# Causal mask of one head pair applied to its probabilities by VectorE instead of to its scores by TensorE

**Profiler page.** One profiled execution on the slowest core, in us unless ns is written; L12 is line 12 of the kernel. 1 busy time (PEld: TensorE's weight loads), 2 busy tenths in 40 slices (PEclk: granted clock), 3 DMA queues, 4 the chain that ended last, 5 costly groups with the idle time before them and its releaser, 6 DMA issues.

```text
span 87.5 us, 1391 instructions; the slowest of 8 cores (86.1 to 87.5 us)
## 1 busy us (share of the span) xinstructions
PE 75.8 (87%) x498; PEld 56.4 (64%) x498; DVE 68.2 (78%) x151; ACT 52.6 (60%) x91; POOL 30.3 (35%) x43
## 2 busy tenths in 40 slices
PE   3990989999599998999999997999999999999400
PEld 1340979999378766673466445854888879999300
DVE  4626793889977899999999936779996959991990
ACT  5031662316999999999659559765894309218130
POOL 7930169410026599999699200000000000000000
PEclk9999999999999999999999999999999999999998
DMA  1939999989999999998300000000000000000003
GB/s 14 255 85 334 346 271 344 341 307 345 307 333 330 354 338 366 330 385 288 141 0 0 0 0 7 0 0 0 0 0 0 0 0 0 7 0 0 0 0 120
DMA packets 2742, 13.01 MB, mean 149 GB/s; under 512 B 304, under 2 KB 816, under 8 KB 1712
## 3 DMA queue, kind: packets, MB, share of 16 engines
q1 hardware_dynamic: 2592, 12.80, 46.5%
q10 hardware_dynamic: 144, 0.13, 0.4%
HBM read 12.66 MB, written 0.26 MB: 148 GB/s over the span
## 4 chain that ended last, share of the span: by engine, by line
PE 61%; DVE 21%; DMA 6%; ACT 4%; issue 3%; SPq 1%; DVEq 0%
PE ps L1010 17%; PE ps L900 7%; PE ps L777 7%; DMA x<-x 6%; PE ps L918 6%; PE ps L1026 5%; DVE mx L630 4%; PE ps L772 4%; PE ps L870 4%; PE ps L940 3%; PE ps L820 2%; PE ps L906 2%; PE ps L969 2%; DVE rope_sum L590 2%; DVE kT L603 1%
## 5 line engine op out<-in xcount | busy, mean ns | idle before, releaser
L372 POOL TENSOR_TENSOR gul<-gu_raw,guh 128x256 fp32r<-128x256 f32 x24 | 20.3, 881 | 10.4 <-ACT guh L409 8.5
L630 DVE TENSOR_REDUCE mx<-ps 128x1 f32<-128x512 f32 (+3 forms) x24 | 13.1, 593 | 1.5 <-PE ps L878 1.3
L475 ACT ACTIVATE probs<-ps 128x384 f32<-128x384 f32 (+1 forms) x24 | 11.5, 533 | 2.3 <-PE ps L906 2.1
L900 PE MATMUL ps<-qT,kT 128*128 128x256 f32 (+2 forms) x32 | 10.9, 392 | 0.0
L870 PE MATMUL ps<-kT,qT 128*128 128x512 f32 (+2 forms) x24 | 9.0, 396 | 0.7 <-ACT qT L423 0.7
L820 PE MATMUL ps<-warm 128*128 128x512 bf16 x23 | 7.4, 470 | 1.3 <-POOL warm L334 1.3
L900 PEld LDWEIGHTS ps<-qT,kT 128*128 128x128 f32 x32 | 5.4, 190 | 3.4 <-ACT probs L475 2.3
L647 DVE TENSOR_TENSOR wdl<-wd_raw,wdh 128x1536 fp32r<-128x1536 f32 (+1 forms) x4 | 6.9, 1723 | 0.1
L1010 PE MATMUL ps<-gul,x2h 128*128 128x512 f32 (+1 forms) x24 | 6.9, 368 | 0.0
L380 ACT ACTIVATE sd<-mv,epsc 128x1 f32<-128x1 f32 x8 | 2.2, 290 | 7.4 <-DVE mv L549 7.4
L409 ACT ACTIVATE guh<-gu_raw 128x1024 fp32r<-128x1024 f32 x6 | 6.3, 1055 | 0.0
(11 more groups left out here) (122 smaller groups left out, 178.9 us busy)
## 6 DMA issues: line engine op xcount, KB each, us to landing
gu_raw<-gu SPq DMA_DIRECT2D x4, 1024.0 KB, 16.8
wd_raw<-wd SPq DMA_DIRECT2D x1, 2816.0 KB, 16.2
gu_raw<-gu SPq DMA_DIRECT2D x1, 1408.0 KB, 26.7
x<-x SPq DMA_DIRECT2D x4, 256.0 KB, 6.1
wq<-wq SPq DMA_DIRECT2D x1, 1024.0 KB, 9.6
wo_raw<-wo SPq DMA_DIRECT2D x1, 1024.0 KB, 23.1
wk<-wk SPq DMA_DIRECT2D x1, 256.0 KB, 5.8
own<-own SPq DMA_DIRECT2D x1, 256.0 KB, 9.7
```

The lines of the kernel that those rows point to most:

```text
L372: ins = pool.tensor_tensor(lo[:, cols], raw[:, cols], hi[:, cols], ALU.subtract)
L475: act.activation(probs[half][:, 2 * pair + e, o:end], ps[:, S_BANK[n % len(S_BANK)], 0:end - o], ACT.Exp, scale=float(SCALE)).then_inc(exp ...
L630: dve.tensor_reduce(mx[j][:, qb, heads[0]:heads[-1] + 1], bank(max_bank(u))[:, 0:(qb + 1) * P * len(heads)].rearrange("p (e n) -> p e n", ...
L900: pe.matmul(dst, kT[:, j, e, kb * P:(kb + 1) * P], src, start=(kb < TB - 1), stop=False, skip_group_check=True)
```

**Old kernel.**

- time, median of 3 runs: 89.96 us (89.04 to 91.37)
- profiled execution, time: 89.69 us
- its span on the slowest core (core 2): 87.5 us (86.1 to 87.5 on the eight)
- PE busy: 75.8 us, 87%
- DVE busy: 68.2 us, 78%
- ACT busy: 52.6 us, 60%
- POOL busy: 30.3 us, 35%
- chain that ended last: PE 61%, DVE 21%, DMA 6%, ACT 4%, issue 3%
- score mask products L906: 24, mean 248 ns
- DMA: 13.01 MB, almost nothing in flight from slice 21 of 40 until the output

**Reference program.**

```python
def reference(x, Wq, Wk, Wv, Wo, w_gate, w_up, w_down):      # x: (2, 512, 512)
    x = x + layernorm(attention(layernorm(x), Wq, Wk, Wv, Wo))
    return x + layernorm(ffn(layernorm(x), w_gate, w_up, w_down))

def attention(h, Wq, Wk, Wv, Wo):     # 32 query heads of 16, 8 key/value heads, rope
    scores = einsum('bkgqd,bkvd->bkgqv', q, k) / sqrt(16)
    scores = where(causal, scores, finfo(float32).min)
    return (softmax(scores) @ v).reshape(...) @ Wo.T

def ffn(h, w_gate, w_up, w_down):     # 512 -> 1376 -> 512
    inter = silu(h / 128 @ w_gate.T) * (h / 128 @ w_up.T)
    q = trunc(clip(inter * 128, -128, 127)).astype(int8)
    return trunc(clip(q @ w_down.T * 128, -128, 127)).astype(int8)
```

**Patch.** Six of the 24 score mask products, those of the third pair (j = 2), are gone; the last score product of a step now signals ScalarE. A new table tile of 128x128 holds 3e38 where a key is allowed and 0 where it isn't. After the exponentials VectorE takes the minimum of this tile and each diagonal block of the pair's probabilities, for both heads at once: four instructions of 128x256, in place. The V steps of the second half wait for them. VectorE's split of the down weight's first piece is spread between these four; the low part of its last piece (`wd3`, two blocks of 512) goes to GpSimd in four pieces of 256, begun after the second LayerNorm. The table load grows by 64 KB.

```diff
--- before.py
+++ after.py
@@ -53,13 +53,15 @@
 IN_SCALE = 128.0
 OUT_SCALE = 128.0
 NEG = -1.0e38
+BIG = 3.0e38
+CAPPED = 2
 PIECE = 256
 CUT = -8192
 SIGN = -2147483648
 HALF_LESS = 0.5 - 2.0 ** -12
 HALF_BITS = int(np.array([HALF_LESS], np.float32).view(np.int32)[0])
 SCALE = 1.0 / np.sqrt(HD)
-T_COSK, T_SINK, T_COSQ, T_SINQ, T_MASK, T_EYE, T_END = np.cumsum([0, TB * HD, TB * HD, HD, HD, P, P]).tolist()
+T_COSK, T_SINK, T_COSQ, T_SINQ, T_MASK, T_CAP, T_EYE, T_END = np.cumsum([0, TB * HD, TB * HD, HD, HD, P, P, P]).tolist()
 
 
 ROPE = [("K", 0), ("K", 1), ("Q", 0), ("Q", 1)]
@@ -230,7 +232,7 @@
         max_split, mt_psum, mt_copied = sem("max_split"), sem("mt_psum"), sem("mt_copied")
         score_psum, exp_done = sem("score_psum"), sem("exp_done")
         pv_psum, pv_copied, pvt_psum = sem("pv_psum"), sem("pv_copied"), sem("pvt_psum")
-        o_ready = sem("o_ready")
+        probs_capped, o_ready = sem("probs_capped"), sem("o_ready")
         ot_psum, ot_copied = sem("ot_psum"), [sem(f"ot_copied{i}") for i in range(2)]
         w_hi = {w: sem(f"{w}_hi") for w in GU + WD_SPLIT}
         w_lo = {w: sem(f"{w}_lo") for w in GU + WD_SPLIT}
@@ -344,7 +346,7 @@
             pool.wait_ge(eye_loaded, 16)
             pool.tensor_copy(identb[:, :], identf).then_inc(masks_ready, 1)
             pool.wait_ge(tab_loaded, 16)
-            pool.tensor_copy(maskb[:, :], tab[:, T_MASK:T_EYE]).then_inc(masks_ready, 1)
+            pool.tensor_copy(maskb[:, :], tab[:, T_MASK:T_CAP]).then_inc(masks_ready, 1)
 
             for t in range(TB):
                 pool.wait_ge(xn_ready[t], 1)
@@ -371,6 +373,15 @@
                     cols = slice(o, o + PIECE)
                     ins = pool.tensor_tensor(lo[:, cols], raw[:, cols], hi[:, cols], ALU.subtract)
                 ins.then_inc(w_lo[name], 1)
+
+            raw, hi, lo = weight("wd3")
+            pool.wait_ge(scale_ready, 1)
+            pool.wait_ge(w_hi["wd3"], 1)
+            for blk in range(raw.shape[1]):
+                for o in range(0, D, PIECE):
+                    cols = slice(o, o + PIECE)
+                    ins = pool.tensor_tensor(lo[:, blk, cols], raw[:, blk, cols], hi[:, blk, cols], ALU.subtract)
+            ins.then_inc(w_lo["wd3"], 1)
 
 
         @block.scalar
@@ -646,10 +657,17 @@
                 dve.wait_ge(w_hi[name], 1)
                 dve.tensor_tensor(lo, raw, hi, ALU.subtract).then_inc(w_lo[name], 1)
 
-            def split(name):
+            def high(name):
                 dve.wait_ge(load_of(name), 16)
                 dve.tensor_copy(weight(name)[1], weight(name)[0]).then_inc(w_hi[name], 1)
-                low(name)
+
+            def cap_probs(kb):
+
+                half, pair = divmod(CAPPED, 2)
+                dve.wait_ge(exp_done, CAPPED * SU + 2 * min(kb, 2) + 2)
+                p = probs_of(half, kb)[:, 2 * pair:2 * pair + 2, 0:P]
+                dve.tensor_tensor(p, p, tab[:, T_CAP:T_EYE].unsqueeze(1).broadcast_to([P, 2, P]),
+                                  ALU.min).then_inc(probs_capped, 1)
 
             def copy_oT(half, part):
                 dve.wait_ge(ot_psum, half + 1)
@@ -657,10 +675,17 @@
                 dve.tensor_copy(dst, src).then_inc(ot_copied[half], 1)
 
             for name in GU_MID:
-                split(name)
+                high(name)
+                low(name)
+            cap_probs(0)
+            high("wd0")
+            cap_probs(1)
+            low("wd0")
+            cap_probs(2)
+            cap_probs(3)
             for half in range(2):
-                split(("wd0", "wd3")[half])
                 if half:
+                    high("wd3")
                     copy_oT(0, 1)
                 t4 = bank(O_BANK[half]).rearrange("p (b e d) -> p b e d", b=TB, d=2 * HD)
                 dve.wait_ge(pvt_psum, half + 1)
@@ -897,11 +922,15 @@
                     dst, src = blocks(k, TB)[:, 0:TB - kb, :], blocks_of(qT[:, j, kb * P:S])
                     if kb == TB - 1:
                         dst, src = blocks(k, TB)[:, 2:4, :], src.broadcast_to([P, 2, P])
-                    pe.matmul(dst, kT[:, j, e, kb * P:(kb + 1) * P], src, start=(kb < TB - 1), stop=False,
-                              skip_group_check=True)
+                    ins = pe.matmul(dst, kT[:, j, e, kb * P:(kb + 1) * P], src, start=(kb < TB - 1),
+                                    stop=(j == CAPPED and kb == PARTS[part][-1]), skip_group_check=True)
+                if j == CAPPED:
+                    ins.then_inc(score_psum, 1)
 
             def score_mask(j, i):
 
+                if j == CAPPED:
+                    return
                 k, n = S_BANK[(j * SU + i) % len(S_BANK)], len(PARTS[i // 2])
                 pe.matmul(blocks(k, TB)[:, 0:2 * n - 1:2, :], maskb[:, :],
                           identb[:, :].unsqueeze(1).broadcast_to([P, n, P]), start=False, stop=True,
@@ -910,6 +939,8 @@
             def times_v(half, kb):
 
                 pe.wait_ge(exp_done, (2 * half + 1) * SU + 2 * min(kb, 2) + 2)
+                if half == CAPPED // 2:
+                    pe.wait_ge(probs_capped, kb + 1)
                 if kb == 0:
 
                     pe.wait_ge(*((pv_copied, 1) if half else (v_copied, TB)))
@@ -1079,7 +1110,8 @@
     own = SHARE * np.arange(QB) + c
     cosq, sinq = rope_tables((np.arange(TB)[:, None] * P + own[None, :]).ravel())
     mask = np.where(np.tile(own, G)[:, None] >= inside[None, :], 0.0, NEG)
-    return np.concatenate([cosk, sink, cosq, sinq, mask, np.eye(P)], axis=1).astype(np.float32)
+    cap = np.where(mask.T == 0.0, BIG, 0.0)
+    return np.concatenate([cosk, sink, cosq, sinq, mask, cap, np.eye(P)], axis=1).astype(np.float32)
 
 
 def kernel(L0_attn_hidden_states, L0_attn_Wq, L0_attn_Wk, L0_attn_Wv, L0_attn_Wo, L0_ffn_w_gate,
```

**Predicted.** TensorE was taken to bound 34 to 47.5 us; of at most 0.54 us of masks removed, 0.35 was taken as gain, with added work off the path, counted from 89.96 us: 89.6 us predicted, range 88.7 to 90.5.

**After the run.** Change in run time: -0.38%.

| | before | after |
|---|---|---|
| median | 89.38 us (20 runs) | 88.98 us (20 runs) |
| ratio after to before | | 0.9962, 95% interval 0.9946 to 0.9978 |
| profiled execution | 89.69 us | 89.07 us |
| span of the slowest core | 87.5 us (core 2) | 87.1 us (core 4) |

The kernel is faster by a little: 0.0038 x 89.38 = 0.34 us, between 0.20 and 0.48 us. The time before was taken again beside that of after, in more runs; its median is 89.38 us, not the 89.96 us of three runs. The ratio leaves out the executions in which some cores ran at a lower clock, so it is not exactly 88.98 / 89.38.

The account below looks back on a forecast made before the run.

Parts of the forecast that it names:

- The bound and the removed work: Third pair's scores, 34 to 47.5 us: TensorE bounds; four single masks at 0.07 us, two double at 0.13, 0.54 at most.
- The part that doesn't arrive: After the last transposes of maxima: ScalarE is tighter, so the two double masks, 0.13 us each, buy little.
- What follows: Copy, transposes, division and projection behind the stage: all move up by as much as its end, taken as 0.35 us.
- The size: Gain of the whole change: 0.35 us taken, between 0.28 and at most 0.54 us.
- the floor of the estimate: Least gain, from the four single masks before the last transposes of maxima: 4 x 0.07 = 0.28 us.
- The added work off the path: Minima 1.5 us in VectorE's 2.6 free, GpSimd's low part 3.5, table load some 0.2: all said to lie off the path.
- The hand-over: VectorE before its copy at 52.55 us: 1.22 us of low part given to GpSimd makes room for the minima.
- The way to the other side: Second half's V steps wait 1.5 us for late minima, kernel takes 91.1 us; no chance of its own given.

**Why the prediction was right, and where its sizes were off.**

- **The bound and the removed work.** It was said that TensorE bounds the stretch, that a mask of one block adds 0.07 us and one of two blocks 0.13, and that the six are worth 0.54 us at most (the second double one is 0.12 us in the chain, so 0.53). Removing the four single masks is the main cause of the measured 0.34 us (0.20 to 0.48): they gave 0.28 us, which is 4 x 0.07. It is read in the stage that runs from TensorE's first scores of the third pair to its transposes of the activations after the first LayerNorm, which fell from 19.77 to 19.49 us. With only the single masks off TensorE this stage took 19.50 us, with only the double ones off 19.76, with none off 19.76.
- **The part that doesn't arrive.** It was said that the double masks buy little, since ScalarE is the tighter engine behind the last transposes of the row maxima. They bought nothing: TensorE got 0.20 us of idle time in their place. The wait named was the queue of the output copy and the exponentials; the one that comes first is ScalarE's copy of the maxima itself, which the last pair's scores need, and ScalarE's queue sets the steps after it. From the transposes of the maxima to the transposes of the first half's output it is 2.77 us with or without masks. With the transposes of the maxima and their copy moved one score step ahead, the stage fell from 19.49 to 19.16 us in the changed kernel and from 19.77 to 19.51 us in the kernel before.
- **What follows.** It was said that everything behind moves up by as much. It did: from the second half's last products with V to the end of the stage it took 9.37 us before and 9.36 after, and from there to the end 27.77 and 27.78 us.
- **The size.** 0.35 us was taken; the stage gave 0.28, the floor of the estimate, and the ratio 0.34 us. The difference of 0.06 us between stage and ratio is inside the interval and isn't explained, so that 0.35 and 0.34 are so near is in part luck. The predicted 89.6 us is 0.6 us above the measured 88.98 because it was counted from a median of three runs, 89.96; the median of 20 was 89.38. The range of 88.7 to 90.5 us holds this 89.38 too, so it would have held a change that did nothing; what tests the mechanism is the stage.
- **The added work off the path.** With all masks kept and everything else of the change in place, the stage took 19.76 us and what follows it 27.77, as before. So this held for the minima and the low part on GpSimd; the larger table load, put at 0.2 us and said to be hidden, lies ahead of the stage and wasn't measured apart. The sizes didn't hold. Four minima were put at 1.5 us and took 0.94 + 0.95 + 0.74 = 2.6 us, all of the 2.6 us that were said to be free. They were priced by a division, 0.37 us each, which reads one input from PSUM and had only the end of a GpSimd piece beside it; the minima read both inputs from SBUF, and the first two ran beside GpSimd. Part came back: VectorE's low part of the first piece of the down weight now runs when GpSimd has finished, 1.75 us in place of 2.17, and VectorE kept 0.73 us of idle time. The first division slipped by 1.65 us against the third pair's first scores (1.4 had been said) and still ended 0.6 us before the transposes that need it. GpSimd's four pieces were put at 3.5 us and took 5.4 us, up to 67.3 us; they are read after 78 us.
- **The hand-over.** Giving the low part of the last piece of the down weight to GpSimd was counted as room for the minima, and it was needed: with it back on VectorE the stage took 19.68 us, 0.19 us of the 0.28 lost.
- **The way to the other side**, products with V that wait for late minima, didn't happen: in the changed kernel (core 4) the last two minima ended at 49.83 us, and the three steps with V that need the last three minima begin at 49.98 us, released by nothing of VectorE.

**What to carry to other kernels.**

An instruction that the chain of waits lists is worth its length only up to the next wait of its engine. Look at the engine that is next to it in that stretch: where an instruction of the other engine starts the moment its predecessor ends, two paths end together, and what is taken off one turns into idle time. Such a tie is read by counting from a common landmark in both traces; here the eight cores agreed to 0.02 us from such a landmark, where 20 whole times left 0.14 us either way. Price work that is added to VectorE by rows with inputs in the same memory and with GpSimd running as well, not by a quiet one.

**What the runs showed of the hardware.**

In these traces VectorE and GpSimd slow each other when both work in SBUF. The same minimum of 128x256 took 0.95 us while GpSimd subtracted and 0.41 us when it was done. One kernel shows both: in the changed kernel with the earlier copy, GpSimd's last piece ended at 46.19 us; VectorE's timeline on core 2:

```profile
43.95 0.95 DVE L669 TENSOR_TENSOR probs<-probs,tab 128x256 f32<-128x256 f32 x1
...
46.92 0.41 DVE L669 TENSOR_TENSOR probs<-probs,tab 128x256 f32<-128x256 f32 x1
```

Behind the second LayerNorm it is seen both ways. VectorE, kernel after, core 4:

```profile
61.79 4.93 DVE L658 TENSOR_TENSOR gul<-gu_raw,guh_late 128x704 fp32r<-128x704 f32 x4
```

Kernel before, core 2:

```profile
62.22 1.68 DVE L647 TENSOR_TENSOR gul<-gu_raw,guh_late 128x704 fp32r<-128x704 f32 x2
...
64.06 1.70 DVE L647 TENSOR_TENSOR gul<-gu_raw,guh_late 128x704 fp32r<-128x704 f32 x2 [0.15 <-ACT guh_late L409]
...
66.60 0.88 DVE L724 SCALAR_TENSOR_TENSOR f_y<-ps,rstd,f_y 128x256 f32<-128x256 f32 x2 [0.84 <-PE ps L1010]
```

The four low parts of 128x704 take 4.93 us beside GpSimd's four pieces, 1.68 + 1.70 us without them, and GpSimd's pieces take 1369 ns in place of a median of 738 for the 24 earlier ones on that core. The 1.5 us cost nothing: VectorE had 0.84 us of idle time before its next instruction, on a product that TensorE makes, and the result of that one has some 2 us to spare before TensorE reads it.

The Trainium skill, "SBUF — State Buffer", section "SBUF: two separate sides", says that the two engines share one pair of ports as an exclusive lock, which whoever starts first holds for the whole instruction, and which a VectorE instruction in a two-port mode, or with two SBUF inputs against a GpSimd instruction that reads SBUF, takes too. The traces agree for the minimum and the low part, which have two SBUF inputs. The high-part copy of 128x1536 has one, and it waits as well; whether it runs in such a mode no run here shows. Changed kernel with the earlier copy, core 2, where GpSimd's piece starts 0.01 us ahead:

```profile
45.46 0.73 POOL L374 TENSOR_TENSOR gul<-gu_raw,guh 128x256 fp32r<-128x256 f32 x1
...
45.47 1.53 DVE L662 CAST wdh<-wd_raw 128x1536 fp32r<-128x1536 f32 x1 [0.57 <-DMA wd_raw<-wd]
```

And core 7 of the same run, where GpSimd has finished:

```profile
46.06 0.96 DVE L662 CAST wdh<-wd_raw 128x1536 fp32r<-128x1536 f32 x1 [1.63 <-DMA wd_raw<-wd]
```

The piece that came first took its usual 0.73 us, and the copy ended 0.81 us behind it, where it takes 0.96 us alone. The low parts say the same: beside GpSimd the second and fourth start 2.70 us apart (62.59 and 65.29), 1.35 us for each pair of instructions, where one strictly after the other would take 0.80 + 0.69 = 1.49 us (from start to start in the kernel before, where neither disturbs the other). So the second of two instructions waits for nearly all of the first, and some 0.15 us of the two overlaps.
